# A windowed-attention and convolution kernel: order of GpSimd's small work, padding, a low part, and the first loads

**Profile.** The page is one execution under the profiler, slowest core; times in us unless marked ns, Lnnn a source line. Parts: engine busy times, 40 slices in busy tenths (PEclk is TensorE's granted clock), DMA queues, the critical chain, the costliest instruction groups (busy, mean ns, idle before and its releaser), DMA issues.

```text
span 947.3 us, 36946 instructions; the slowest of 8 cores (928.3 to 947.3 us)
## 1 busy us (share of the span) xinstructions
PE 900.0 (95%) x15846; PEld 734.6 (78%) x15846; DVE 777.6 (82%) x1261; ACT 722.3 (76%) x1350; POOL 678.3 (72%) x930
## 2 busy tenths in 40 slices
PE   5899999999999899999999999999999999999996
PEld 4778888887778787877878778888888778787863
DVE  3266566679998899989989899788898899889886
ACT  0576666679987898879977887778778799779664
POOL 0554544577878877888778777777768888787656
PEclk9899999999999999999999988888889999999998
DMA  7600003000130004000130004000000000000112
GB/s 160 205 3 3 3 2 105 2 7 26 36 114 31 17 29 131 30 27 21 40 110 31 17 29 128 23 21 26 20 29 30 18 30 29 19 31 26 38 52 104
DMA packets 18739, 42.73 MB, mean 45 GB/s; under 512 B 2960, under 2 KB 15760, under 8 KB 17680
## 3 DMA queue, kind: packets, MB, share of 16 engines
q1 hardware_dynamic: 18432, 40.11, 13.6%
q10 hardware_dynamic: 144, 0.26, 0.1%
HBM read 20.64 MB, written 19.73 MB: 43 GB/s over the span
## 4 chain that ended last, share of the span: by engine, by line
PE 46%; POOL 24%; DVE 11%; issue 10%; ACT 7%; DMA 2%; SPq 0%; POOLq 0%; DVEq 0%; ACTq 0%
PE psR L457 18%; PE psO L457 8%; POOL yt L1023 8%; PE psS L484 6%; POOL P L1001 5%; POOL sT L994 5%; PE psS L524 5%; DVE psC L1361 4%; PE psO L541 4%; PE psR L628 3%; POOL xts L1010 2%; ACT prod L843 2%; DMA Xm<-in_x 1%; ACT PT L784 1%; DVE sT L1239 1%
## 5 line engine op out<-in xcount | busy, mean ns | idle before, releaser
L1023 POOL TENSOR_TENSOR yt<-yt,prod 128x448 f32<-128x448 f32 (+1 forms) x232 | 243.0, 1052 | 29.2 <-ACT prod L843 7.4
L1361 DVE SCALAR_TENSOR_TENSOR psC<-x1m,weff,psC 128x392 f32<-128x392 f32 (+1 forms) x378 | 232.4, 615 | 12.6 <-ACT psC L804 10.0
L994 POOL TENSOR_TENSOR sT<-sT,mx 128x392 f32<-128x392 f32 x192 | 156.5, 843 | 115.2 <-DVE mx L1246 114.8
L1001 POOL TENSOR_TENSOR P<-P,rc 128x392 f32<-128x392 f32 x192 | 157.6, 850 | 69.2 <-DVE rc L1261 68.8
L457 PE MATMUL psR<-xn,wm 128*128 128x400 f32 x384 | 169.7, 524 | 5.1 <-ACT qm L750 4.0
L457 PE MATMUL psR<-wm,xn 128*128 128x192 f32 x512 | 140.8, 358 | 2.6 <-ACT km L753 1.6
L843 ACT ACTIVATE prod<-x1t,weff 128x448 f32<-128x448 f32 (+1 forms) x232 | 134.7, 629 | 2.4 <-POOL yt L1023 1.1
L1239 DVE TENSOR_TENSOR sT<-psS,BM 128x1176 f32<-128x1176 f32 x64 | 88.3, 1380 | 55.2 <-PE psS L484 55.0
L1254 DVE TENSOR_REDUCE sm<-P 128x24 f32<-128x1176 f32 x64 | 88.1, 1376 | 54.4 <-ACT P L775 53.0
L457 PE MATMUL psR<-xts,wth 128*128 128x400 f32 x192 | 130.0, 677 | 0.0
L457 PE MATMUL psO<-om,wm 128*128 128x392 f32 x256 | 116.0, 536 | 10.8 <-DVE ots L1268 10.5
(11 more groups left out here) (137 smaller groups left out, 1914.4 us busy)
## 6 DMA issues: line engine op xcount, KB each, us to landing
Xm<-in_x SPq DMA_DIRECT2D x7, 1568.0 KB, 8.4
out<-ym SPq DMA_DIRECT2D x48, 196.0 KB, 2.0
Xt<-in_x SPq DMA_DIRECT2D x16, 392.0 KB, 10.0
out<-yt SPq DMA_DIRECT2D x23, 224.0 KB, 2.3
out<-ym SPq DMA_DIRECT2D x10, 224.0 KB, 2.6
Xm<-in_x SPq DMA_DIRECT2D x4, 392.0 KB, 11.2
out<-yt SPq DMA_DIRECT2D x7, 140.0 KB, 1.8
out<-Xm SPq DMA_DIRECT2D x2, 252.0 KB, 2.3
```

The costliest lines, as they stand in the source:

```text
L994: TT(v, v, per_window(mx[:, u, :]), ALU.subtract).then_inc(centred, 1)
L1001: TT(v, v, per_window(rc[:, u, :]), ALU.mult).then_inc(probs, 1)
L1023: TT(acc, acc, product(q, i), ALU.add).then_inc(conv_p, 1)
L1361: v_.scalar_tensor_tensor(out=out, in0=v, scalar=weff[:, n % 2, 0, tap:tap + 1], in1=acc, op0=ALU.mult, op1=ALU.add).then_inc(conv_m, 1)
```

**Old kernel.**

| | before |
|---|---|
| time, median of 3 | 958.37 us (943.76 to 968.41) |
| the profiled execution, its own time | 949.09 us |
| its span | 947.3 us, cores 928.3 to 947.3 us |
| granted TensorE clock, share of full, by core | 0.95 to 0.988 |
| the same on the slowest core, 500 to 600 and 600 to 700 us | 0.89, 0.81 |
| busy: TensorE, VectorE, ScalarE, GpSimd | 900.0, 777.6, 722.3, 678.3 us |
| TensorE busy, 0 to 24 and 24 to 48 us | 13.0, 21.4 us |
| TensorE busy, 900 to 947 us | 36.6 us |
| GpSimd, tail adds (L1023) | 243.0 us in 232 |
| GpSimd, score centring (L994) and probabilities (L1001) | 156.5 and 157.6 us in 192 each |

**Task.**

```python
# layer 0: shifted 7x7 window attention on a group-normalised input, 6 heads of 32 channels
x = x + _L0_conv_ref(_gn(x), qkv_w, qkv_b, proj_w, proj_b, rel_table)
# layer 1: depthwise 3x3 convolution on a group-normalised input
x = x + _L1_conv_ref(_gn(x), w, b)
...
xs = jnp.roll(x, (-SHIFT, -SHIFT), axis=(1, 2))        # windows, 8 x 8 of 49 tokens
attn = jnp.einsum('bwihd,bwjhd->bwhij', q, k) + bias + mask
out = jnp.einsum('bwhij,bwjhd->bwihd', softmax(attn), v) @ proj_w + proj_b
...
m, s = mean and variance over (H, W, 6 channels of a group); (g - m) / sqrt(s + 1e-5)
```

**Modification.** GpSimd: the small arithmetic of the norms stands ahead of the probabilities; the bias is added to the means by GpSimd instead of VectorE; the padding of an image is done in one piece between the tail adds, with its column copies two slots earlier. VectorE: in slot r = 2 the low part of the attention's tail channels comes before the convolution's seventh tap, and the input statistics of that slot move to the next; the second gather comes after the low part. The last tail step of the last image is built in free room of the input buffer. The first image's tail channels are loaded by ScalarE's queue, and of TensorE's filler steps (two matmuls each in the trace) three fall away in one place and one in another.

```diff
+        def tail_y(img, q):
+            if (img, q) == (IMAGES - 1, STEPS - 1):
+                base = (IMAGES - 1) % NX * XS + sum(j[3] for j in LATE) * WW
+                return Xm[:, base:base + tail_rows(q) * WW]
+            return yt[:, q % 2, 0:tail_rows(q) * WW]
...
@@ sync
             first_main(0)
-            first_main(1)
-            for p0, c0 in ((0, 0), (64, half)):
-                sp.dma_start(Xt[p0:p0 + 64, 0:half], x[0, 128:192, c0:c0 + half]).then_inc(x_first_tail, 16)
-            first_main(2)
-            first_main(3)
+            for i in range(1, 4):
+                first_main(i)
...
@@ tensor
                     fold()
-                    keep_busy(4)
+                    keep_busy(3)
...
                     averages(0, a1[0], 0, b)
-                    if a1[0] == 0:
-                        keep_busy(3)
...
@@ scalar
             act.dma_start(G[:, :, :], gavg).then_inc(groups_loaded, 16)
+            for p0, c0 in ((0, 0), (64, PIX // 2)):
+                act.dma_start(Xt[p0:p0 + 64, 0:PIX // 2], x[0, 128:192, c0:c0 + PIX // 2]).then_inc(x_first_tail, 16)
...
                 if share == 0:
-                    if g >= 2:
+                    if (n, q) == (IMAGES - 1, STEPS - 1):
+
+                        act.wait_ge(resid, 4 * ALL)
+                    elif g >= 2:
...
@@ gpsimd
             def second_moments(k, n):
                 pool.wait_ge(taken[k], upto(2, n, 1, IMAGES - 1))
+                if k:
+                    pool.wait_ge(gathered[1], upto(4, n, 4, IMAGES - 1))
...
+            def columns(n):
+                copy = nc.gpsimd.tensor_copy
+                pool.wait_ge(resid, upto(4, gidx(n, STRIPS - 1), 4))
+                copy(x1main(n, 1, MAIN_ROWS - 2, 1, 3), x1main(n, 1, MAIN_ROWS - 2, 57, 3)).then_inc(fixed, 1)
+                copy(x1tail(n, 0, 128, 1, TAIL_ROWS - 2, 1, 3), x1tail(n, 0, 128, 1, TAIL_ROWS - 2, 57, 3)).then_inc(fixed, 1)
+
+            def means_with_bias(n):
+                pool.wait_ge(bias_ready, 3)
+                pool.wait_ge(gathered[1], upto(4, n, 3, IMAGES - 1))
+                TT(mv[:, 1, :, 0], mv[:, 1, :, 0], bp[:, :], ALU.add).then_inc(gathered[1], 1)
...
@@ gpsimd slot, after the three centre calls
+                if closes(*e1):
+                    means_with_bias(e1[0])
                 if tail_streamed(*c1):
                     add_products(*c1, c1[1] % 2 * 2 + 1)
-                if tail:
-                    add_products(*c, c[1] % 2 * 2 + 0)
                 if closes(*e3) and e3[0] < IMAGES - 1:
                     pads(e3[0], 0)
-                if live(*s):
-                    normalise(*s, 0)
-                    normalise(*s, 1)
-                    normalise(*s, 2)
-                if live(*m):
-                    if live(*s):
-                        pool.wait_ge(probs, upto(3, gidx(*s), 3))
-                    low_tail(*m)
+                    pads(e3[0], 1)
+                elif tail:
+                    add_products(*c, c[1] % 2 * 2 + 0)
...
                 if closes(*e2):
                     conv_weights(e2[0])
-                if closes(*e3) and e3[0] < IMAGES - 1:
-                    pads(e3[0], 1)
+                if live(*s):
+                    normalise(*s, 0)
+                    normalise(*s, 1)
+                    normalise(*s, 2)
+                if live(*m):
+                    if live(*s):
+                        pool.wait_ge(probs, upto(3, gidx(*s), 3))
+                    low_tail(*m)
+                if closes(*e1) and e1[0] < IMAGES - 1:
+                    columns(e1[0])
+                if closes(*e3) and e3[0] < IMAGES - 1 and tail:
+                    add_products(*c, c[1] % 2 * 2 + 0)
...
@@ vector slot
-                if closes(*e):
+                if (n, r) == (IMAGES, 2):
                     norm_gather(1, e[0])
...
-                if (n, r) == (IMAGES, 1):
+                if (n, r) == (IMAGES, 1) or r == 2 and live(*o):
                     o_lows(*o)
                 if conv:
                     convolve(*c, 6)
-                if live(*a) and a[0] > 1:
+                if live(*a) and a[0] > 1 and r != 2:
                     x_statistics(*a, 0)
+                    if r == 3:
+                        x_statistics(a[0], a[1] - 1, 1)
                     x_statistics(*a, 1)
                 if a[0] == 0:
                     x_statistics(*a, 1)
-                    if a[1] == STRIPS // 2 - 1:
-                        for k in range(STRIPS // 2):
-                            x_statistics(0, k, 0)
+                    if a[1] < STRIPS // 2:
+                        x_statistics(*a, 0)
...
-                if live(*o) and (n, r) != (IMAGES, 1):
+                if live(*o) and (n, r) != (IMAGES, 1) and r != 2:
                     o_lows(*o)
+                if closes(*e) and n < IMAGES:
+                    norm_gather(1, e[0])
```

More of the change, by code:

```diff
@@ L358, in _ @@
         def _(sp):
-            half, pair = PIX // 2, 2 * TOK
+            pair = 2 * TOK
             def first_main(i):
@@ L428, in store_step @@
                 sp.dma_start(y_tail[IMAGES - 1, :, q * TAIL_STEP * WW:(q * TAIL_STEP + tail_rows(q)) * WW],
-                             yt[:, q % 2, 0:tail_rows(q) * WW]).then_inc(stored_t[q % 2], 16)
+                             tail_y(IMAGES - 1, q)).then_inc(stored_t[q % 2], 16)
             for k in range(len(EARLY) + 1):
@@ L832, in products @@
                 if share == 0:
-                    if g >= 2:
+                    if (n, q) == (IMAGES - 1, STEPS - 1):
+                        act.wait_ge(resid, 4 * ALL)
+                    elif g >= 2:
                         act.wait_ge(stored_t[q % 2], 16 * ((STEPS_DONE + q if n == IMAGES - 1 else g) // 2))
-                    A(yt[:, q % 2, 0:tail_rows(q) * WW].rearrange("p (a b) -> p a b", b=WW), shifted(TAPS[0]),
+                    A(tail_y(n, q).rearrange("p (a b) -> p a b", b=WW), shifted(TAPS[0]),
                       ACT.Identity, scale=weff[:, n % 2, 1, TAPS[0]:TAPS[0] + 1], bias=b2[:, n % 2, 1:2]).then_inc(prods, 1)
@@ L1015, in add_products @@
                 q, g = r // 2, made(n, r)
-                acc = yt[:, q % 2, 0:tail_rows(q) * WW]
+                acc = tail_y(n, q)
                 for i in (2 * share, 2 * share + 1):
@@ L1103, in pads @@
                 after(1, n, 11)
-                pool.wait_ge(resid, upto(4, gidx(n, STRIPS - 1), 4))
-                copy(x1main(n, 1, R - 2, 1, 3), x1main(n, 1, R - 2, 57, 3)).then_inc(fixed, 1)
-                copy(x1tail(n, 0, 128, 1, C - 2, 1, 3), x1tail(n, 0, 128, 1, C - 2, 57, 3)).then_inc(fixed, 1)
                 fixes(1)
@@ L1339, in norm_gather @@
                     v_.bn_aggr(mv[:, 1, 1, :], st2[:, 1, 0:5, :]).then_inc(gathered[k], 1)
-                    dve.wait_ge(gathered[k], upto(4, n, 3, IMAGES - 1))
-                    v_.tensor_tensor(mv[:, 1, :, 0], mv[:, 1, :, 0], bp[:, :], ALU.add).then_inc(gathered[k], 1)
             def convolve(n, r, i):
```

**Predicted.** TensorE was taken to bound the kernel, busy 900.0 of 947.3 us; 9 + 3.3 + 1.4, about 14 us, less some 2 us for clock, took 12 us off 958.4 us: 946 us, 8 times in 10 between 931 and 962 us.

**After the run.** The kernel now needs 3.0% less time.

The changed kernel takes 916.35 us (median of 6 runs, 914.01 to 933.55) against 958.92 us before (942.96 to 968.41). The ratio is 0.9703, 95% interval 0.9672 to 0.9733: 3.0% faster, about 28 us of 943 us. That ratio, and not that of the medians, is read here, because it leaves out executions in which one die ran long at a lower clock; the profiled execution of before has some of that too, on cores 2 and 3, so the two traces are compared on core 1, and in medians over the cores.

A forecast was written before the change was run, and what follows sets the result against it.

The forecast's parts named there:

- TensorE bounds the kernel: Whole kernel: TensorE is busy 900.0 of 947.3 us, and almost nothing of its matmuls changes.
- the gain lies at the handover: Between 48 and 900 us TensorE idles about 22 us, most of it where one image hands over to the next.
- only TensorE's idle time can be won: TensorE's idle time of 47.3 us: 14.7 us before 48 us, 10.4 us after 900 us, about 22 us between.
- the term for the handover: Where one image hands over to the next: not 19 us but half is won, 9 us.
- moving work does not lose it: GpSimd's reordered work: moving it does not lose it, so half of 19 us is counted, 9 us.
- TensorE's wait for the low part: At the handover TensorE waits for VectorE's low part, 10.5 us in eleven waits; the change takes it ahead of the statistics.
- The clock: A denser TensorE may be granted less clock (0.81 from 600 to 700 us already): some 2 us lost.
- The end: Last tail step no longer waits for a store to empty its buffer: some 3.3 us of GpSimd's 3.62 us idle go.
- The start: Six filler matmuls between the two averages took 2.77 us; ScalarE and GpSimd need about half, so 1.4 us come off.
- The strongest way to the other side: Small arithmetic, waiting for ScalarE's averages, delays probabilities 2 us in four slots per image; about 980 us; slower by over 2%: 0.11.
- TensorE's waits of 4.5 and 4.0 us: At the handover TensorE waits for the query and key evictions queued behind ScalarE's first tap, 4.5 and 4.0 us.
- The base: Whole kernel: the 12 us gain was taken off a time before of 958.4 us, giving 946 us.

**Why the prediction was wrong.**

Forecast were 946 us (931 to 962), about 12 us off 958 us or 1.3%; measured 916.35 us, 3.0% by the ratio of 0.9703 (0.9672 to 0.9733), about 28 us. The direction was right, and the forecast gain less than half of the measured one. In the following slot 3, for example, is the time from the first score matmul of an image's third strip to that of its fourth, and the middle is the time from the first scores of all to those of the last strip. The main cause of the outcome is that TensorE's short pauses where one image hands over to the next became shorter in three places at once: at full clock an image takes 102.7 us instead of 106.1 us. With the padding's place changed alone the kernel took 0.986 of the time before, with VectorE's order alone 0.9852, with GpSimd's small arithmetic alone 0.9858: three causes of about one size, 13 to 14 us each, which overlap.

- That TensorE bounds the kernel and that the gain lies at the handover: right. The middle fell from 829.3 to 800.3 us (medians of the cores), the start rose by 1.0 us and the end fell by 1.1 us. That only TensorE's idle time can be won: half right. Its idle time in the middle fell from 29.4 to 14.7 us, and its busy time, with the same matmuls, from 799.6 to 785.5 us. The clock, below, is a part of that; the rest of the busy time stays open.
- The step that failed most is the term for the handover, put at 9 us for all three reorderings by taking half of ScalarE's 18.7 us of waits for the padding; the middle fell by 29 us. The reason given, that moving work does not lose it, missed that GpSimd had idle time to put it into: on core 1 its waits ahead of the probabilities fell from 67.6 to 27.2 us. The whole wait for the padding went, and the padding's place alone was worth 13 us. A second wait of the same size was left out of the sum, ScalarE's wait for the input norm's scale, 20.0 us in eight waits on core 1: GpSimd made the scale behind 3.4 us of probabilities and low part. With the arithmetic moved alone it fell to 1.4 us and slot 7 from 13.4 to 12.1 us. And TensorE's wait for the low part, 10.5 us, was named but stood in the sum at nothing; VectorE's order alone was worth 14 us. Of the 29 us some 22 us are left for the waits, an estimate that takes the kernel with TensorE's pauses filled (822.1 us in the middle, nearly no half-clock stretch) for the one before at full clock: 822.1 - 800.3.
- The low part: the wait was seen, the reason only in part. Beside the order, a two-column add on VectorE ahead of it took 1.09 us, as long as the GpSimd add beside it ran, and 0.16 us where the GpSimd instruction beside it was nearly over. With VectorE's order alone slot 3 fell from 14.9 to 12.9 us.
- The clock: forecast as a loss of 2 us, because a denser TensorE might be granted less. It was a gain. The granted 0.81 from 600 to 700 us that it leaned on stood on cores 2 and 3 of that execution, for 159 us. With the start and the end changed alone such a stretch stood on cores 6 and 7, while TensorE was as idle as before (29.1 against 29.4 us in the middle); the trace of the changed kernel, the denser one, has none. So nothing on record ties it to a denser TensorE. What the handover does is the reverse: short stretches at 1.2 GHz instead of 2.4 GHz begin around or up to 2 us behind TensorE's pauses of 1.9 us (slot 3) and 1.1 us (slot 6), 40 of them before, while slots 1, 7 and 8, with pauses of 0.5 to 0.7 us, had none. After, 13 were left, all in slot 3, where a pause of 1.0 us is left. With filler matmuls in the two pauses, and nothing else changed, 2 were left and the kernel took 0.9936 (0.9904 to 0.9969) of the time before, some 6 us less. The Trainium skill ("TensorE: Matmul & The Clock Gate", section "What's actually happening") states that the clock is set by how busy the array has been recently; by that statement, the trace agrees, in the count of 40 against 2.
- The end: 3.3 us forecast. GpSimd's wait behind the store fell from 3.62 to 0.51 us, and with the start and the end changed alone the end took 2.9 us less. In the changed kernel only 1.1 us is left, because on seven of eight cores the half-clock stretch there lasts 6.8 instead of 3.4 us; between cores with the same stretch it is 2.7 us (74.8 to 72.1 us, 76.4 to 73.7 us). Why the stretch is longer there was not tested.
- The start: 1.4 us forecast, 1.0 us lost. The fillers' time came off, but with the tail statistics between the main ones VectorE waited 7.49 us for the tails' landing, and on the slowest core the gather began 1.6 us later (21.02 against 19.38 us). The sum looked at the fillers only. Five kernels with the old start reached the first scores at 33.6 to 35.3 us, three with the new one at 36.1 to 36.5 us.
- The strongest way to the other side, small arithmetic that holds up the probabilities, is there in small. In slots 3 to 5 VectorE's order alone won 1.6 us of an image, and together with the arithmetic 0.5 us: 1.1 us given back, an estimate of 8 us over seven handovers. With the bias add alone put back on VectorE, slot 3 falls from 14.3 to 12.9 us, but slot 4 rises from 13.0 to 14.0 us, because TensorE waits for GpSimd's low part behind the moments and the probabilities; the kernel took 911.45 us (ratio 0.9623, 0.9504 to 0.9743). The price of that way, 980 us, does not come out of its terms: 2 us in four slots of eight images are 64 us, and 980 us is 22 us above 958 us.
- Two readings, which change no term: the busy times of 13.0 and 21.4 us up to 48 us leave 13.6 us idle, not 14.7 us, and TensorE's waits of 4.5 and 4.0 us are both for the query eviction, none for the key's.
- The base: 12 us were taken off the median of 958 us, while the ratio puts the kernel before at about 943 us. That made the absolute number high by some 15 us and has nothing to do with the change.

**What to carry to other kernels.**

Add up every wait of the engine next to the bottleneck in a handover, not the largest alone: here the padding (20.3 us) and the scale (20.0 us) each fed TensorE's pauses, and an operation of 0.2 us that others wait for belongs into a gap of its engine, not behind 3.4 us of bulk work. Gains of reorderings around one pause don't add: 16.5, 15.8 and 15.4 us alone gave 29 us together, in part because they removed the same time and in part because one put GpSimd's work ahead of what the other had made early (1.1 us of each image). A pause of a microsecond on TensorE that brings a stretch at half clock costs more than itself where nothing behind it waits (1.5 us more in slot 3), and nothing where a wait behind it shrinks by as much (slot 6 of the kernel before; with that wait gone, 1.4 us). So filling a pause that can't be removed may be worth a try (6 us here).

**What was not expected of the hardware.**

- Around and behind pauses of 1.0 to 1.2 us (slot 6, and slot 3 after the change) and of 1.9 us (slot 3) stretches at half clock began, though not behind every one; with the pauses filled, 2 of 40 were left. So the faster schedule ran at a higher granted clock: 0.985 against 0.968 on core 1.
- An add of 128 x 2 elements on VectorE lasted until the GpSimd instruction beside it ended: 1.09 us beside one of 1.14 us that had begun 0.06 us earlier, 0.85 us beside one of 0.95 us begun 0.12 us earlier, 0.16 us beside one of 0.84 us that was nearly over, and 0.16 us where none ran. Of the 64 such adds of the kernel before, 48 ended 14 to 22 ns behind the GpSimd add beside them.
